# Gathering experts' tokens through a table of places: a routed MLP inside a four-layer kernel on one core

## Chip, cores and metric

One Trainium2 chip, one core of it in use. The metric is the device time of the kernel in microseconds, the median of several executions. The profile is one further execution, taken by the hardware profiler; the trace's times count from the first instruction of that execution.

## What is computed

The kernel runs a small network over 8 images of 192 channels and 16 x 16 places, that is 2048 tokens of 192 numbers: a delta-rule mixer, an expert MLP, a deformable convolution and a token-choosing mixture. The change lies in the expert MLP alone. Each token is normed, scored against 8 experts, sent to the two best, and the two results are mixed by their gates:

```python
router_logits = jnp.einsum('btc,ce->bte', x, w_gate)
router_probs = jax.nn.softmax(router_logits, axis=-1)
top_p, top_i = jax.lax.top_k(router_probs, K)            # K = 2 of NE = 8
top_p = top_p / jnp.sum(top_p, axis=-1, keepdims=True)
...
h = jax.nn.gelu(h, approximate=True)                     # h: 768 wide, of the chosen expert
...
o = jnp.einsum('btck,btk->btc', o, top_p)
...
t = t + _L0_ffn_ref(_ln_t(t), L0_ffn_w_fc, L0_ffn_w_proj, L0_ffn_w_gate)
```

## The kernel before

The program is a chain of stages. Each stage is a block in which the five engines run their own instruction lists and meet only at semaphores; at its end all engines meet at a barrier, the semaphores of the stage are cleared on GpSimd (line 91 in the helper), and the next block begins. Nothing of a later stage runs ahead of that barrier, apart from loads issued early.

Two stages matter. `route_experts` (tiles named `re_`) holds the 2048 tokens as 16 tiles of 128 rows, `NT` = 16, and works through them in B = 8 rounds of two tiles. In a round VectorE takes the statistics of the next pair and norms the present pair into `re_tn` (L114), GpSimd computes the reciprocal deviation `re_rs` between the two (L133), TensorE transposes the pair into `re_pC` (four transposes, L788), ScalarE copies that to `re_tC` (L775), and TensorE multiplies it with the router weights into `re_pG` (L793). Then VectorE alone turns the logits into places: the two best experts of each token, a running count by expert, and for each of the 4096 token-expert pairs a row number in a list in which each expert's tokens fill whole tiles of 128 rows. The row numbers are `conv_pos` (L869). GpSimd then writes each pair's normed token to its row of the list in DRAM, `tokens_by_expert`, with 32 indirect DMAs of 128 rows (L766). The list has 40 tiles, `NTI`, and SP fills it with zeros beforehand from a tile `re_zero` (L750). SP also loads the weights of all experts, `ffn_wf` and `ffn_wp`, and of the later convolution.

`expert_tiles` (tiles `et_`) runs 40 turns, one for each tile of 128 rows of the list: SP loads the tile into `et_xs` (L911), TensorE transposes it (L943), multiplies it with the first weights of the tile's expert (L952), ScalarE applies the GELU (L930), TensorE transposes the hidden values (L961) and multiplies them with the second weights (L969), VectorE copies the result to `et_ys` (L1000) and GpSimd stores it in `outputs_by_expert` (L919). The input tiles are double-buffered: the load of tile i waits until the transposes of tile i-2 are done. TensorE's list is written by hand so that the first product of tile i+1 stands between the two halves of tile i, and the transposes of tile i+2 at the end of turn i. The next stage gathers each token's two results back by `conv_pos`.

Of the kernel before, what the change touches and what calls it, by code (L numbers as in the profile page):

```python
# [30 lines left out]
NCH = L // CH  # L31
NE, HID = 8, 768
HJ = HID // P
NTI = 2 * NT + NE
TAPS = 9
OM = 3 * TAPS
OMP = 32
# [8 lines left out]
def bcast(ap, axis, n):  # L46

    shape = list(ap.shape)
    return ap.unsqueeze(axis).to_broadcast(shape[:axis] + [n] + shape[axis:])


def steps(eng, n, step):


    step(0, 0)
    with eng.Fori(0, n // 2 - 1) as c:
        step(2 * c + 1, 1)
        step(2 * c + 2, 0)
    step(n - 1, 1)
# [640 lines left out]
def route_experts(nc, io, k, f, cw, s_cw):  # L700


    with ExitStack() as ctx:
# [7 lines left out]
        zero = p.sb("zero", [P, C])  # L711
# [21 lines left out]
        pG = p.ps("pG", [P, 512])  # L733
        pP = p.ps("pP", [P, 512])
        pN = p.ps("pN", [P, 512])
        (s_c, s_one1, s_z, s_zd, s_stat, s_mv, s_ve, s_rstd, s_tn, s_tt, s_tc, s_lg, s_mx, s_sh, s_ex, s_top, s_den, s_idx, s_idf, s_rec,
         s_gate, s_one, s_both, s_cnt, s_cum, s_cmp, s_tl, s_tb, s_cmt, s_tef, s_te, s_pl, s_plb, s_sel, s_posf, s_pos, s_sc) = p.sems(
            "c one1 z zd stat mv ve rstd tn tt tc lg mx sh ex top den idx idf rec gate one both cnt cum cmp tl tb cmt tef te pl plb sel "
            "posf pos sc")
# [17 lines left out]
        @block.gpsimd  # L757
        def _(g):
            g.memset(zero[:], 0.0).then_inc(s_z, 1)
            steps(g, B, lambda b, x: rstd(g, b, w[x], k["mhalf"], s_ve, s_rstd))  # L760
            g.wait_ge(s_zd, 16)
            g.wait_ge(s_tn, 2 * B)
            g.wait_ge(s_pos, 1)
            for t in range(NT):
                for j in range(2):
                    g.indirect_dma_start(f["list"], bass.IndirectOffsetOnAxis(ap=f["pos"][:, t, j:j + 1], axis=0), tn[:, t, :], None,  # L766
                                         bounds_check=NTI * P - 1).then_inc(s_sc, 16)
            g.wait_ge(s_sc, 16 * 2 * NT)
# [12 lines left out]
        @block.tensor
        def _(pe):
            def step(b, x):
# [5 lines left out]
                last.then_inc(s_tt, 1)  # L789
                pe.wait_ge(s_tc, b + 1)  # L790
# [12 lines left out]
            pe.matmul(pP[:, 0:NT * NE], tri[:], both[:].rearrange("p t e -> p (t e)"), start=True, stop=True).then_inc(s_cnt, 1)  # L803
            pe.matmul(pN[:, 0:NT * NE], ones[:], both[:].rearrange("p t e -> p (t e)"), start=True, stop=True).then_inc(s_cnt, 1)

        @block.vector
        def _(v):
# [59 lines left out]
            v.tensor_reduce(posf[:], sel[:], AXX, ALU.add).then_inc(s_posf, 1)  # L867
            v.wait_ge(s_posf, 1)
            v.tensor_copy(f["pos"][:], posf[:]).then_inc(s_pos, 1)  # L869

            v.tensor_tensor(cmt[:], bcast(tnum[:], 2, NE - 1), bcast(tb[:, 1:NE], 1, NTI), ALU.is_ge).then_inc(s_cmt, 1)
            v.wait_ge(s_cmt, 1)
            v.tensor_reduce(tef[:], cmt[:], AXX, ALU.add).then_inc(s_tef, 1)
            v.wait_ge(s_tef, 1)
            v.tensor_copy(f["expert"][:], tef[0:1, :]).then_inc(s_te, 1)


def expert_tiles(nc, io, k, f):
# [3 lines left out]
    with ExitStack() as ctx:  # L882
# [15 lines left out]
        def pairs(eng, step):  # L898

            step(0, 0)  # L900
            with eng.Fori(0, NTI // 2 - 2) as c:
                step(2 * c + 1, 1)
                step(2 * c + 2, 0)
            for i in range(NTI - 3, NTI):
                step(i, i % 2)

        @block.sync
        def _(sp):
            def load(i, x):
                since(sp, s_tx, i - 1)  # L910
                sp.dma_start(xs[x][:], f["list"][ds(i * P, P), :]).then_inc(s_ld[x], 16)  # L911

            steps(sp, NTI, load)

        @block.gpsimd
        def _(g):
            def store(i, x):
                g.wait_ge(s_ys, i + 1)
                g.dma_start(f["back"][ds(i * P, P), :], ys[x][:]).then_inc(s_st[x], 16)  # L919

            steps(g, NTI, store)
            for x in range(2):
                g.wait_ge(s_st[x], 16 * NTI // 2)

        @block.scalar
        def _(act):
            def step(i, x):
                act.wait_ge(s_h, i + 1)
                since(act, s_th, i)
                nc.scalar.activation(hid[:].rearrange("p (a c) -> p a c", a=2), pH[:, :, 0:HW], ACT.Gelu_apprx_tanh).then_inc(s_gl, 1)  # L930

            steps(act, NTI, step)

        @block.tensor
        def _(pe):
# [1008 lines left out]
def program(nc, io, out, stages=99):  # L1944
    with ExitStack() as ctx:
# [27 lines left out]
        with ExitStack() as conv:  # L1973
            q = Pool(nc, conv, "conv")
            cw = {"wom": q.sb("wom", [HC, 2, TAPS, OMP]), "bom": q.sb("bom", [P, 1]), "sum4": q.sb("sum4", [P, OM]), "wd": q.sb("wd", [HC, 2, TAPS * C]),
                  "pb": q.sb("pb", [P, C]), "base": q.sb("base", [P, TPB, 2 * TAPS]), "grid": q.sb("grid", [P, SIDE])}
            (s_cw,) = q.sems("weights")
            f = {"gate": q.sb("gate", [P, NT, 2]), "pos": q.sb("pos", [P, NT, 2], U32),
                 "list": nc.dram_tensor("tokens_by_expert", (NTI * P, C), F32, kind="Internal").ap(),
                 "back": nc.dram_tensor("outputs_by_expert", (NTI * P, C), F32, kind="Internal").ap()}  # L1980
# [43 lines left out]
def layouts(a):  # L2024
# [78 lines left out]
```

## Time and profile before

| what | us |
|---|---|
| median of 3 executions | 1309.79 |
| their range | 1309.52 to 1310.66 |
| the profiled execution, its own time | 1307.08 |
| span of the trace (first to last instruction) | 1305.4 |
| TensorE busy in the span | 994.8 (76%) |
| VectorE busy | 612.4 (47%) |
| ScalarE busy | 403.9 (31%) |
| GpSimd busy | 160.3 (12%) |

The busy shares are averages over stages with different limits, so they say little about this change. The stretch to look at runs from about 314 us, where the routing stage begins, to about 654 us, where the convolution begins. The granted clock of TensorE in a view is a share of 2.4 GHz, so 0.50 is its lower level of 1.2 GHz.

### The profile page before, as it was taken

What the parts mean: (1) busy time and instruction counts of PE and PEld (TensorE: products, weight loads), DVE (VectorE), ACT (ScalarE), POOL (GpSimd) and SP (SyncE); (2) the same over time, 40 slices, a digit from 0 to 9 for tenths busy, and PEclk for the clock granted to TensorE, in tenths of its full rate; (3) what the DMA queues carried; (4) which work ended last, traced back from release to release, by engine and by line L of the source; (5) the groups of instructions that cost most, each with busy time, mean ns of one, the idle gap of its engine ahead of it and who ended that gap; (6) DMA issues with size and microseconds to landing.
All of it is one profiled execution on the core that took longest, in us unless ns stands there. A gap on an engine that the chain in (4) does not pass through costs nothing. (4 is left out here: it accounts for less than half of the span.)

```text
span 1305.4 us, 31977 instructions
## 1 busy us (share of the span) xinstructions
PE 994.8 (76%) x12650; PEld 780.7 (60%) x12651; DVE 612.4 (47%) x1344; ACT 403.9 (31%) x717; POOL 160.3 (12%) x178
## 2 busy tenths in 40 slices
PE   7847417776504999999759999999824289999997
PEld 5637416765402777777527777777723267777775
DVE  5644678996400232232244444443278544444433
ACT  3434326772100111111022222222221044555553
POOL 0000002442072100000041111100012000000000
PEclk9977757998555999999969999999955599999999
DMA  2111100003951110111010000000011000000000
GB/s 63 31 18 18 14 0 2 0 0 96 289 151 40 36 36 30 36 36 30 25 37 13 13 13 12 12 0 0 7 53 40 6 1 1 7 7 6 11 8 13
DMA packets 52229, 39.60 MB, mean 30 GB/s; under 512 B 31089, under 2 KB 47217, under 8 KB 51857
## 3 DMA queue, kind: packets, MB, share of 16 engines
q1 hardware_dynamic: 47186, 28.69, 8.3%
q0 software_dynamic: 4992, 10.23, 2.5%
q8 instruction: 32, 0.52, 0.2%
q14 instruction: 19, 0.16, 0.0%
HBM read 24.75 MB, written 12.58 MB: 29 GB/s over the span
## 5 line engine op out<-in xcount | busy, mean ns | idle before, releaser
L952 PE MATMUL et_pH<-ffn_wf,et_xT 96*128 x320 | 117.3, 511 | 3.8 <-DVE et_xT L992 0.6
L1665 PE MATMUL mx_pF<-mx_yC,all_w 97*128 97x256 f32 x384 | 97.6, 403 | 1.4 <-ACT mx_yC L1579 0.8
L1170 PE MATMUL dc_pY<-dc_yk,dc_sm 128*128 128x192 f32 x576 | 95.7, 328 | 0.7 <-ACT dc_sm L1109 0.7
L1170 PEld LDWEIGHTS dc_pY<-dc_yk,dc_sm 128*128 128x128 f32 x576 | 93.4, 190 | 3.8 <-issue 3.8
L1148 PE MATMUL dc_pK<-conv_wd,dc_tC 96*128 96x432 f32 x256 | 94.8, 529 | 0.0
L930 ACT ACTIVATE et_hid<-et_pH 128x768 f32<-128x768 f32 x40 | 32.4, 811 | 200.5 <-PE et_pH L952 200.5
L1880 DVE TENSOR_REDUCE mx_nmz<-mx_pS 128x8 f32<-128x2048 f32 x24 | 55.0, 2293 | 83.4 <-PE mx_pS L1710 83.3
L1000 DVE COPY et_ys<-et_pO 128x192 f32<-128x192 f32 x40 | 14.3, 358 | 157.7 <-PE et_pO L969 157.7
L1665 PEld LDWEIGHTS mx_pF<-mx_yC,all_w 97*128 97x128 f32 x384 | 73.3, 198 | 23.6 <-issue 8.8
L969 PEld LDWEIGHTS et_pO<-ffn_wp,et_hT 128*128 128x128 f32 x480 | 80.2, 190 | 11.7 <-issue 1.4
L952 PEld LDWEIGHTS et_pH<-ffn_wf,et_xT 96*128 96x128 f32 x320 | 59.3, 195 | 46.3 <-issue 15.7
L969 PE MATMUL et_pO<-ffn_wp,et_hT 128*128 x480 | 84.7, 326 | 1.1 <-DVE et_hT L997 1.1
L1148 PEld LDWEIGHTS dc_pK<-conv_wd,dc_tC 96*128 96x128 f32 x256 | 48.1, 190 | 41.3 <-issue 41.3
L382 POOL TENSOR_TENSOR dc_nMp<-delta_nM,all_bp 96x768 f32<-96x768 f32 x16 | 40.0, 2501 | 197.5 <-SPq L525 135.4
L943 PE MATMUL et_pX<-all_ident,et_xs 128*96 128x128 f32 x80 | 15.8, 280 | 56.3 <-DMA et_xs<-tokens_by_expert 56.3
L1606 ACT ACTIVATE mx_pe<-mx_pS 128x1024 f32<-128x1024 f32 x48 | 46.5, 1021 | 33.8 <-PE mx_pS L1726 33.6
L1238 DVE TENSOR_TENSOR conv_y<-dc_pY,conv_pb 128x384 f32<-128x384 f32 (+1 forms) x8 | 4.5, 558 | 109.6 <-PE dc_pY L1170 109.6
L1100 ACT COPY dc_yk<-dc_pK 128x432 f32<-128x432 f32 x64 | 33.2, 518 | 61.9 <-PE dc_pK L1148 61.9
L919 POOL DMA_DIRECT2D outputs_by_expert<-et_ys x40 | 21.7, 542 | 224.0 <-DVE et_ys L1000 224.0
L943 PEld LDWEIGHTS et_pX<-all_ident,et_xs 128*96 128x96 f32 x80 | 10.2, 129 | 58.7 <-issue 57.3
L992 DVE COPY et_xT<-et_pX 96x256 f32<-96x256 f32 x40 | 16.4, 410 | 54.9 <-PE et_pX L943 54.9
L997 DVE COPY et_hT<-et_pT 128x768 f32<-128x768 f32 x40 | 38.3, 957 | 7.3 <-PE et_pT L961 5.5
(273 smaller groups left out, 1901.7 us busy)
## 6 DMA issues: line engine op xcount, KB each, us to landing
ffn_wf<-in_wf SPq DMA_DIRECT2D x8, 576.0 KB, 17.0
ffn_wp<-in_wp SPq DMA_DIRECT2D x8, 576.0 KB, 17.0
tokens_by_expert<-re_zero SPq DMA_DIRECT2D x1, 3840.0 KB, 14.7
et_xs<-tokens_by_expert SPq DMA_DIRECT2D x40, 96.0 KB, 1.9
outputs_by_expert<-et_ys POOLq DMA_DIRECT2D x40, 96.0 KB, 1.9
dp_xs<-in_x SPq DMA_DIRECT2D x8, 192.0 KB, 2.6
delta_V<-delta_Vt SPq DMA_DIRECT2D x96, 16.0 KB
out<-mx_yo SPq DMA_DIRECT2D x8, 192.0 KB, 2.1
```

Of the source, the lines that this page charges most:

```text
L382: return eng.tensor_tensor(out[:].rearrange("p g (h i) -> p g h i", h=blocks), bcast(src, 2, blocks), bcast(mask[:].rearrange("p (h i) -> ...
L930: nc.scalar.activation(hid[:].rearrange("p (a c) -> p a c", a=2), pH[:, :, 0:HW], ACT.Gelu_apprx_tanh).then_inc(s_gl, 1)
L943: last = pe.transpose(x3[:, h, :], xs[x][:, h * HC:(h + 1) * HC], k["ident"][:])
L952: last = pe.matmul(pH[:, a, 0:HW], xT[x][:, h, :], f["wf"][:, h, ds(e, 1), a * HW:(a + 1) * HW].rearrange("p e c -> p (e c)"), start=h == ...
L969: last = pe.matmul(pO[x][:, 0:C], hT[:, j // 3, j % 3, :], f["wp"][:, ds(e, 1), j, :].rearrange("p e c -> p (e c)"), start=j == 0, stop=j ...
L997: v.tensor_copy(hT[:], pT[:, :, 0:3, :]).then_inc(s_ht, 1)
L1100: nc.scalar.copy(yk[:, t, q * QK:(q + 1) * QK], pK[q % 2][:, 0:QK]).then_inc(s_yk, 1)
L1148: last = pe.matmul(pK[q % 2][:, 0:QK], tC[:, h, t * P:(t + 1) * P], wd[:, h, q * QK:(q + 1) * QK], start=h == 0, stop=h == 1)
L1170: last = pe.matmul(y3[:, t, :], sm[:, q, t * P:(t + 1) * P], yk[:, q % 2, (q // 2) * C:(q // 2 + 1) * C], start=q == 0, stop=q == NK - 1)
L1606: last = nc.scalar.activation(pe_[:, 2 * a:2 * a + 2, :, :], pS[:, 2 * a:2 * a + 2, :, :], ACT.Exp)
L1665: last = pe.matmul(bank[:, a, :], w1[:, h, col + a * P:col + (a + 1) * P], yC[x][:, h, :], start=h == 0, stop=h == 1)
L1880: v.tensor_reduce(nmz[:, :, :, 0].rearrange("p t q -> p q t"), pS[:], AXX, ALU.max, negate=True).then_inc(s_nm, 1)
```

## The change

Instead of writing tokens into a padded list, the changed kernel writes the normed tokens once, in their own order, to DRAM (`tokens`, one DMA for each of the 8 rounds, on GpSimd's queue, between the rounds' norms). The list is replaced by a table: for each row of each tile, the number of the token that belongs there (`conv_slot`, 128 x 39). It is built on chip. Each row number is cut into its tile (upper bits) and its row in the tile (lower 7 bits); VectorE writes both as one-hot rows (`re_ish`, 39 wide and multiplied by the token's number, and `re_isl`, 128 wide), and TensorE sums 32 products of the two into `re_pI`, the even ones in the rows 0 to 38 and the odd ones in the rows 64 to 102. ScalarE copies both parts to `re_owner`, one more product adds and turns them, and VectorE writes the table. In `expert_tiles` GpSimd then gathers each tile's rows with an indirect DMA through the table, and SP stores the results. The zeroed list and the 32 scatters are gone. The list has 39 tiles in place of 40, since 4096 pairs of 8 experts fill at most 32 + 7 tiles. Last, in the routing rounds TensorE transposes the tokens of the next round ahead of the logits of the present one.

```diff
-NTI = 2 * NT + NE
+NTI = 2 * NT + NE - 1
+HI = 64
...
         @block.sync
...
-            sp.wait_ge(s_z, 1)
-            sp.dma_start(f["list"].rearrange("(t p) c -> p t c", p=P), bcast(zero[:], 1, NTI)).then_inc(s_zd, 16)
+            for dst, name in ((low, "low"), (ident2, "ident2"), (number, "number")):
+                sp.dma_start(dst[:], io[name]).then_inc(s_hn, 16)
...
         @block.gpsimd
...
-            steps(g, B, lambda b, x: rstd(g, b, w[x], k["mhalf"], s_ve, s_rstd))
-            g.wait_ge(s_zd, 16)
-            g.wait_ge(s_tn, 2 * B)
-            g.wait_ge(s_pos, 1)
-            for t in range(NT):
-                for j in range(2):
-                    g.indirect_dma_start(f["list"], bass.IndirectOffsetOnAxis(ap=f["pos"][:, t, j:j + 1], axis=0), tn[:, t, :], None,
-                                         bounds_check=NTI * P - 1).then_inc(s_sc, 16)
-            g.wait_ge(s_sc, 16 * 2 * NT)
+            def step(b, x):
+                rstd(g, b, w[x], k["mhalf"], s_ve, s_rstd)
+                g.wait_ge(s_tn, 2 * b + 2)
+                g.dma_start(f["tok"][ds(b * TPB * P, TPB * P), :].rearrange("(t p) c -> p t c", p=P),
+                            tn[:, ds(2 * b, 2), :]).then_inc(s_tok, 16)
+
+            steps(g, B, step)
+            g.wait_ge(s_tok, 16 * B)
...
         @block.scalar
...
+            act.wait_ge(s_in, 1)
+            act.wait_ge(s_z, 1)
+            for q in range(2):
+                nc.scalar.copy(owner[HI * q:HI * q + NTI, :], pI[HI * q:HI * q + NTI, :]).then_inc(s_ow, 1)
...
         @block.tensor
...
+            channel_major(0, 0)
             pe.wait_ge(s_c, 16 * 5)
             for b in range(B):
-                step(b, b % 2)
+                if b + 1 < B:
+                    channel_major(b + 1, (b + 1) % 2)
+                logits(b, b % 2)
...
+            for n in range(2 * NT):
+                q, quarter = n % 2, n // (NT // 2)
+                pe.wait_ge(s_isl, quarter + 1)
+                pe.wait_ge(s_ish, 2)
+                last = pe.matmul(pI[HI * q:HI * q + NTI, :], ish[:, n, :], isl[:, n, :], start=n < 2, stop=n >= 2 * NT - 2)
+            last.then_inc(s_in, 1)
+            pe.wait_ge(s_ow, 2)
+            pe.matmul(pS[:], owner[:], ident2[:], start=True, stop=True).then_inc(s_sl, 1)
...
             v.tensor_copy(f["pos"][:], posf[:]).then_inc(s_pos, 1)
+            v.wait_ge(s_pos, 1)
+            pos = f["pos"][:].rearrange("p t j -> p (t j)")
+            v.tensor_scalar(cut[:, 0, :], pos, P - 1, None, ALU.bitwise_and).then_inc(s_cut, 1)
+            v.tensor_scalar(cut[:, 1, :], pos, 7, None, ALU.logical_shift_right).then_inc(s_cut, 1)
...
+            v.tensor_tensor(ish[:], bcast(tnum[:], 1, 2 * NT), bcast(cuf[:, 1, :], 2, NTI), ALU.is_equal).then_inc(s_ish, 1)
...
+            v.tensor_tensor(ish4, ish4, bcast(number[:], 2, 2 * NTI), ALU.mult).then_inc(s_ish, 1)
+            for n in range(4):
+                part = slice(n * NT // 2, (n + 1) * NT // 2)
+                v.tensor_tensor(isl[:, part, :], bcast(low[:], 1, NT // 2), bcast(cuf[:, 0, part], 2, P), ALU.is_equal).then_inc(s_isl, 1)
...
+            v.wait_ge(s_sl, 1)
+            v.tensor_copy(f["slot"][:], pS[:])
...
 def expert_tiles(nc, io, k, f):
...
         @block.sync
...
-            def load(i, x):
-                since(sp, s_tx, i - 1)
-                sp.dma_start(xs[x][:], f["list"][ds(i * P, P), :]).then_inc(s_ld[x], 16)
...
+            def store(i, x):
+                sp.wait_ge(s_ys, i + 1)
+                sp.dma_start(f["back"][ds(i * P, P), :], ys[x][:]).then_inc(s_st[x], 16)
...
         @block.gpsimd
...
-            def store(i, x):
-                g.wait_ge(s_ys, i + 1)
-                g.dma_start(f["back"][ds(i * P, P), :], ys[x][:]).then_inc(s_st[x], 16)
...
+            for i in range(NTI):
+                x = i % 2
+                if i >= 2:
+                    g.wait_ge(s_tx, i - 1)
+                    g.wait_ge(s_ld[x], 16 * (i // 2))
+                g.indirect_dma_start(xs[x][:], None, f["tok"], bass.IndirectOffsetOnAxis(ap=f["slot"][:, i:i + 1], axis=0),
+                                     bounds_check=NT * P - 1).then_inc(s_ld[x], 16)
```

On TensorE, the first rounds of the routing stage before the change (`re_pC` is written by the transposes, `re_pG` by the logits; the numbers behind the names are the two buffers):

```order
L788 MATMUL re_pC0<-all_ident,re_tn 96x128 x4
L793 MATMUL re_pG<-re_wg,re_tC0 128x8 x4
L788 MATMUL re_pC1<-all_ident,re_tn 96x128 x4
L793 MATMUL re_pG<-re_wg,re_tC1 128x8 x4
L788 MATMUL re_pC0<-all_ident,re_tn 96x128 x4
```

On the same engine, the same place of the changed kernel:

```order
L802 MATMUL re_pC0<-all_ident,re_tn 96x128 x4
L802 MATMUL re_pC1<-all_ident,re_tn 96x128 x4
L809 MATMUL re_pG<-re_wg,re_tC0 128x8 x4
L802 MATMUL re_pC0<-all_ident,re_tn 96x128 x4
L809 MATMUL re_pG<-re_wg,re_tC1 128x8 x4
```

The logits of a round now stand behind the transposes of the next round.

On GpSimd, the end of the routing stage and the first store of the tile stage before the change (`re1_rs` is the last round's norm; the rows between the two DMAs are the end of the stage):

```order
L133 TENSOR_TENSOR re1_rs<-re1_ve,all_mhalf 128x2
L766 DMA tokens_by_expert<-re_tn,conv_pos 5120x192 x32
L703 UNCONDITIONAL_BRANCH
L90 ISA
L915 UNCONDITIONAL_BRANCH
L919 DMA outputs_by_expert<-et_ys0 128x192
```

On GpSimd, the same place of the changed kernel:

```order
L134 TENSOR_TENSOR re1_rs<-re1_ve,all_mhalf 128x2
L774 DMA tokens<-re_tn 128x2x192
L704 UNCONDITIONAL_BRANCH
L91 ISA
L963 UNCONDITIONAL_BRANCH
L970 DMA et_xs0<-tokens,conv_slot 128x192
L970 DMA et_xs1<-tokens,conv_slot 128x192
```

The 32 scatters are gone from the end of the stage, a store of tokens stands behind this round's norm as behind every other round's, and the gathers open the next stage.

## Rows read from the trace of the kernel before

**Rows 1.** Windows: stretch, us; busy PE, PEld, DVE, ACT, POOL; granted clock, DMA share, GB/s.

```profile
313.80:345.70 31.90, 22.54 (x96) 18.86 (x96) 13.23 (x65) 5.93 (x9) 6.11 (x9) 0.51 0.94 272
360.90:407.00 46.10, 0.00 (x0) 0.00 (x0) 0.06 (x1) 0.01 (x1) 31.39 (x32) 0.50 0.39 116
407.00:648.90 241.90, 231.86 (x1120) 175.98 (x1120) 65.83 (x120) 33.70 (x41) 21.69 (x40) 0.97 0.11 33
```

**Rows 2.** Tile `re_tn`: the scatters (ns min/median/max, first and last start), and their landing.

```profile
L766 POOL DMA_INDIRECT tokens_by_expert<-re_tn,conv_pos x32: 969/973/1232, 361.0 to 400.9; - x32
...
DMA to landing us min/median/max: 2.3/2.3/9.1
```

**Rows 3.** Timeline (start, us, engine, line): places ready, first load and first product of tiles.

```profile
359.74 0.18 DVE L869 CAST conv_pos<-re_posf 128x32 uint32<-128x32 f32 x1
...
406.98 23.18 SPq L911 DMA_DIRECT2D et_xs<-tokens_by_expert  x6
...
409.05 0.64 PE L943 MATMUL et_pX<-all_ident,et_xs 128*96 128x128 f32 x2 [56.34 <-DMA et_xs<-tokens_by_expert]
```

**Rows 4.** Timeline, routing rounds on TensorE: the first transposes, the last logits.

```profile
317.48 1.09 PE L788 MATMUL re_pC<-all_ident,re_tn 128*96 128x128 f32 x4 [7.10 <-DMA re_tnum<-in_tnum]
...
343.72 1.88 PE L793 MATMUL re_pG<-re_wg,re_tC 96*128 96x8 f32 x8 [0.67 <-ACT re_tC L775]
```

**Rows 5.** Timeline: norm of round 0 on VectorE, `re_rs` of a later round on GpSimd.

```profile
316.01 0.66 DVE L114 TENSOR_SCALAR re_tn<-all_X,re_mv,re_rs 128x192 f32<-128x192 f32 x2
...
318.22 0.69 POOL L133 TENSOR_TENSOR re_rs<-re_ve,all_mhalf 128x2 f32<-128x2 f32 x1 [1.28 <-DVE re_ve L107]
```

**Rows 6.** Timeline, the last two stores of the tiles and the next stage's first instruction.

```profile
642.32 0.36 DVE L1000 COPY et_ys<-et_pO 128x192 f32<-128x192 f32 x1 [3.83 <-PE et_pO L969]
...
643.34 0.54 POOL L919 DMA_DIRECT2D outputs_by_expert<-et_ys  x1 [5.11 <-DVE et_ys L1000]
...
646.32 0.36 DVE L1000 COPY et_ys<-et_pO 128x192 f32<-128x192 f32 x1 [2.39 <-PE et_pO L969]
646.98 0.54 POOL L919 DMA_DIRECT2D outputs_by_expert<-et_ys  x1 [3.10 <-DVE et_ys L1000]
653.60 0.63 POOL L1052 MEMSET dc_tP<- 96x648 f32 x1 [6.08 <-POOLq L91]
```

**Rows 7.** Tile `outputs_by_expert`: all stores (ns min/median/max, first and last start).

```profile
L919 POOL DMA_DIRECT2D outputs_by_expert<-et_ys x40: 539/539/610, 424.5 to 647.0; - x40
```

**Rows 8.** Groups by line: a one-hot product on VectorE (busy us, mean ns).

```profile
L840 DVE TENSOR_TENSOR re_one<-re_iota,re_idf 128x256 f32<-128x256 f32 x1 | 0.4, 426 | 0.0
```

**Rows 9.** Timeline: a wide VectorE product, a ScalarE copy, a TensorE product at 1.2 GHz.

```profile
295.41 1.74 DVE L382 TENSOR_TENSOR dc_nbKd<-delta_nbK,all_bd 96x1536 f32<-96x1536 f32 x1
...
301.16 0.32 ACT L614 COPY delta_Vt<-dc_pO 128x192 f32<-128x192 f32 x1 [1.20 <-PE dc_pO L645]
...
352.08 0.64 PE L804 MATMUL re_pN<-re_both,re_ones 128*128 128x128 f32 x2
```

**Rows 10.** Chain that ended last: 16 products in quarters of the array, 16 in all of it.

```profile
1057.15 1.00 PE mx_pN L1735 x16
...
1102.32 3.46 PE mx_pF L1665 x16
```

**Rows 11.** DMA issues: KB each (plain ones), median us from issue to landing.

```profile
et_xs<-tokens_by_expert SPq DMA_DIRECT2D x40, 96.0 KB, 1.9
outputs_by_expert<-et_ys POOLq DMA_DIRECT2D x40, 96.0 KB, 1.9
dc_got<-outputs_by_expert,conv_pos POOLq DMA_INDIRECT x32, 2.7
```

**Rows 12.** Waits: a stage that began behind a stage without DMAs.

```profile
DVE re_ones L817 <- PEq L91: 1.7, 1, 1.7
```

**Rows 13.** Tile `ffn_wp`: weight loads (ns min/median/max, first and last start), and their landing.

```profile
L753 SPq DMA_DIRECT2D ffn_wp<-in_wp x8: 593/1034/2830, 326.5 to 342.9; - x8
...
DMA to landing us min/median/max: 8.7/17.0/22.3
```

More of the change, by code:

```diff
@@ L710, in route_experts @@
         ones = p.sb("ones", [P, P])
-        zero = p.sb("zero", [P, C])
+        low = p.sb("low", [P, P])
+        ident2 = p.sb("ident2", [P, NTI])
+        number = p.sb("number", [P, NT])
+        cut = p.sb("cut", [P, 2, 2 * NT], U32)
+        cuf = p.sb("cuf", [P, 2, 2 * NT])
+        isl = p.sb("isl", [P, 2 * NT, P])
+        ish = p.sb("ish", [P, 2 * NT, NTI])
+        owner = p.sb("owner", [P, P])
         w = [norm_buffers(Pool(nc, ctx, f"re{x}")) for x in range(2)]
@@ L735, in route_experts @@
         pN = p.ps("pN", [P, 512])
[L736 to L739, printed above, removed]
+        pI = p.ps("pI", [P, P])
+        pS = p.ps("pS", [P, NTI])
+        (s_c, s_one1, s_z, s_stat, s_mv, s_ve, s_rstd, s_tn, s_tt, s_tc, s_lg, s_mx, s_sh, s_ex, s_top, s_den, s_idx, s_idf, s_rec,
+         s_gate, s_one, s_both, s_cnt, s_cum, s_cmp, s_tl, s_tb, s_cmt, s_tef, s_te, s_pl, s_plb, s_sel, s_posf, s_pos, s_cut, s_cuf, s_isl, s_ish, s_hn, s_in, s_ow, s_sl, s_tok) = p.sems(
+            "c one1 z stat mv ve rstd tn tt tc lg mx sh ex top den idx idf rec gate one both cnt cum cmp tl tb cmt tef te pl plb sel "
+            "posf pos cut cuf isl ish hn in ow sl tok")
         lg3 = pG[:, 0:NT * NE].rearrange("p (t e) -> p t e", t=NT)
@@ L758, in _ @@
         def _(g):
[L759 to L768 removed]
+            g.memset(owner[:], 0.0).then_inc(s_z, 1)
+            def step(b, x):
[5 more added lines that the diff above has]
+            g.wait_ge(s_tok, 16 * B)
         @block.scalar
@@ L789, in step, with logits @@
                 last.then_inc(s_tt, 1)
+            def logits(b, x):
                 pe.wait_ge(s_tc, b + 1)
@@ L869, in _ @@
             v.tensor_copy(f["pos"][:], posf[:]).then_inc(s_pos, 1)
+            v.wait_ge(s_pos, 1)
+            pos = f["pos"][:].rearrange("p t j -> p (t j)")
+            v.tensor_scalar(cut[:, 0, :], pos, P - 1, None, ALU.bitwise_and).then_inc(s_cut, 1)
+            v.tensor_scalar(cut[:, 1, :], pos, 7, None, ALU.logical_shift_right).then_inc(s_cut, 1)
+            v.wait_ge(s_cut, 2)
+            v.tensor_copy(cuf[:], cut[:]).then_inc(s_cuf, 1)
+            v.wait_ge(s_cuf, 1)
+            v.wait_ge(s_hn, 16 * 3)
+            v.tensor_tensor(ish[:], bcast(tnum[:], 1, 2 * NT), bcast(cuf[:, 1, :], 2, NTI), ALU.is_equal).then_inc(s_ish, 1)
+            v.wait_ge(s_ish, 1)
+            ish4 = ish[:].rearrange("p (t j) h -> p t (j h)", j=2)
+            v.tensor_tensor(ish4, ish4, bcast(number[:], 2, 2 * NTI), ALU.mult).then_inc(s_ish, 1)
+            for n in range(4):
+                part = slice(n * NT // 2, (n + 1) * NT // 2)
+                v.tensor_tensor(isl[:, part, :], bcast(low[:], 1, NT // 2), bcast(cuf[:, 0, part], 2, P), ALU.is_equal).then_inc(s_isl, 1)
             v.tensor_tensor(cmt[:], bcast(tnum[:], 2, NE - 1), bcast(tb[:, 1:NE], 1, NTI), ALU.is_ge).then_inc(s_cmt, 1)
@@ L900, in pairs @@
             step(0, 0)
-            with eng.Fori(0, NTI // 2 - 2) as c:
+            n = (NTI - 3) // 2
+            with eng.Fori(0, n) as c:
                 step(2 * c + 1, 1)
                 step(2 * c + 2, 0)
-            for i in range(NTI - 3, NTI):
+            for i in range(2 * n + 1, NTI):
                 step(i, i % 2)
@@ L908, in _ @@
         def _(sp):
-            def load(i, x):
-                since(sp, s_tx, i - 1)
-                sp.dma_start(xs[x][:], f["list"][ds(i * P, P), :]).then_inc(s_ld[x], 16)
-            steps(sp, NTI, load)
+            def store(i, x):
+                sp.wait_ge(s_ys, i + 1)
+                sp.dma_start(f["back"][ds(i * P, P), :], ys[x][:]).then_inc(s_st[x], 16)
+            pairs(sp, store)
+            for x in range(2):
+                sp.wait_ge(s_st[x], 16 * ((NTI + 1 - x) // 2))
         @block.gpsimd
         def _(g):
-            def store(i, x):
-                g.wait_ge(s_ys, i + 1)
-                g.dma_start(f["back"][ds(i * P, P), :], ys[x][:]).then_inc(s_st[x], 16)
-            steps(g, NTI, store)
-            for x in range(2):
-                g.wait_ge(s_st[x], 16 * NTI // 2)
+            for i in range(NTI):
[5 more added lines that the diff above has]
+                                     bounds_check=NT * P - 1).then_inc(s_ld[x], 16)
         @block.scalar
@@ L930, in step @@
                 nc.scalar.activation(hid[:].rearrange("p (a c) -> p a c", a=2), pH[:, :, 0:HW], ACT.Gelu_apprx_tanh).then_inc(s_gl, 1)
-            steps(act, NTI, step)
+            pairs(act, step)
         @block.tensor
@@ L1978, in program @@
             f = {"gate": q.sb("gate", [P, NT, 2]), "pos": q.sb("pos", [P, NT, 2], U32),
-                 "list": nc.dram_tensor("tokens_by_expert", (NTI * P, C), F32, kind="Internal").ap(),
+                 "slot": q.sb("slot", [P, NTI], U32),
+                 "tok": nc.dram_tensor("tokens", (NT * P, C), F32, kind="Internal").ap(),
                  "back": nc.dram_tensor("outputs_by_expert", (NTI * P, C), F32, kind="Internal").ap()}
@@ L2043, in layouts @@
         "thr": np.tile(np.arange(NT, dtype=np.float32) * P, (P, 1)),
+        "low": np.tile(np.arange(P, dtype=np.float32), (P, 1)),
+        "ident2": np.tile(np.eye(HI, dtype=np.float32)[:, :NTI], (2, 1)),
+        "number": (np.arange(NT)[None, :] * P + np.arange(P)[:, None]).astype(np.float32),
         "tnum": np.tile(np.arange(NTI, dtype=np.float32), (P, 1)),
```

2 lines of the change are left out of this document (1 added, 1 removed).

## The prediction

> **What bounds the kernel now.** I read the windows first, then the timeline at their edges, then the tiles and groups. The windows [rows 1] divide the expert MLP into three stretches. In the routing rounds TensorE is busy 22.5 of 31.9 us at a granted clock of 0.51, that is 1.2 GHz. From 360.9 to 407.0 us TensorE does nothing and VectorE almost nothing; only GpSimd works. From 407.0 to 648.9 us TensorE is busy 231.9 of 241.9 us at 0.97: the tile stage is TensorE's own. So the middle stretch is the expensive one. The reader is to see in [rows 2] what fills it: 32 scatters issued from 361.0 to 400.9 us, one per 1.28 us, each some 0.97 us of GpSimd's time. In [rows 3] the places are ready at 359.92 us (359.74 + 0.18), the first load is issued at 406.98 us, and the first transposes start at 409.05 us, after 56.3 us of idleness put down to that load. Between places and first tile lie 49.1 us in which the program waits for GpSimd's issues, a barrier and one load.
>
> The tile stage stores a tile every (647.0 - 424.5) / 39 = 5.71 us [rows 7].
>
> **Part 1: turns ahead of the logits.** Eight rounds last from 317.48 us to the end of the last logits at 343.72 + 1.88 = 345.60 us [rows 4], 3.51 us each. Each contains 0.67 us in which TensorE waits for ScalarE's copy between transposes and logits [rows 4]. With the next transposes put between them that copy is covered, so a round costs TensorE 3.51 - 0.67 = 2.84 us. The logits of round 0 now stand behind the transposes of round 1, which need the norm of round 1, and that one now comes later: GpSimd issues the tokens' store of round 0 between two norms. What is queued behind that wait on GpSimd is the next `re_rs`, and VectorE's next norm waits for it. A turn of this ring is the norm, 0.66 us, and `re_rs`, 0.69 us [rows 5], the delay from VectorE's end to the start of a store on GpSimd, 0.30 us (646.98 - 646.68) to 0.66 us (643.34 - 642.68) [rows 6], and the store's issue. A store of 128 rows took 0.54 us [rows 7]; this one has 256 rows, so 0.54 to 1.08 us. With 0.1 us of handovers: 2.3 to 3.2 us. I take 2.75 us, the middle, as nothing shows whether issue time follows rows. Round 0's norm ends at 316.67 us [rows 5], round 1's at 319.4 us. TensorE then needs seven times 2.84 us and the last logits, 1.88 us: 341.2 us, 4.4 us earlier than before. At a ring of 3.2 us the last norm ends at 339.1 us, and 1.09 us of transposes and two logits of 1.8 us end at 343.8 us, 2.6 us worse.
>
> The wait for five constants, which holds TensorE until 317.48 us [rows 4], moves behind the first transposes and ends before its place is reached. Three constants more on SP's queue are loaded ahead of the weights, and the zeroed list leaves it. The stores of tokens land long before the gathers read them; one under a busy queue took up to 9.1 us [rows 2], and more than 30 us lie between.
>
> **Part 2: places to table.** The chain on VectorE from logits to places is the same 359.92 - 345.60 = 14.3 us, so places come at 355.5 us. Then three small operations at about 0.18 us (the cast in [rows 3]). For the products, 256 elements took 0.426 us [rows 8] and 1536 took 1.74 us [rows 9], 1.03 ns an element; hence 1.45 us each for the two of 1248, and 1.22 us for the first quarter of 1024. With handovers TensorE may begin 4.8 us behind the places. Its 32 products are 64 passes of 128 columns. At 1.2 GHz, where TensorE stood here, two passes took 0.64 us, of which one alone is 0.42 us [rows 9], so one follows the other after 0.22 us: 14 us if all follow one another. But even and odd products write different halves of the array. No products of that shape are in this trace; the nearest are products in quarters, 16 passes of 256 columns in 1.00 us, against 3.46 us for 16 passes of 256 columns over the whole array, both at full clock [rows 10]: four quarters work nearly four at once. So I take two at once, 7.0 us and 0.2 us for the end, and keep 14 us as the upper bound. The later quarters of `re_isl` come every 1.2 us and stay ahead. Then ScalarE's two copies (0.32 us for the first [rows 9], by estimate 0.2 us more for the second, which is queued behind it), the turning product (0.64 us) and VectorE's copy (0.18 us), 1.5 us with handovers. The table stands 4.8 + 7.2 + 1.5 = 13.5 us behind the places. ScalarE, which waits here, has nothing behind it before the stage's end; VectorE's three operations on the tiles' experts run under TensorE's products and cost nothing (about 1 us without that cover).
>
> The Trainium skill has a price for the missing shape: by TensorEngine Tiling (Array Packing), section Tiling Modes, two tiles of 128 x 64 work in parallel, so the sum by the page is the same 7 us and not 14; no run here shows that shape yet.
>
> **Part 3: the handover.** Before, the last scatter lands about 400.9 + 2.3 = 403.2 us [rows 2], and the first load comes 3.8 us later [rows 3]. Behind a stage without DMAs it took 1.7 us [rows 12]. Now GpSimd's DMAs are long done and a VectorE copy ends the stage: I take 2.5 us, 1.7 and 3.8 being the ends. Then a gather: 2.7 us from issue to landing in the nearest kind [rows 11], 2.8 us with the handover, against 2.07 us before. First transposes: 355.5 + 13.5 + 2.5 + 2.8 = 374.3 us, against 409.05 us: **34.8 us** gained, the 4.4 us of part 1 among them. The weights can't be late: their last load was issued by 342.9 us and landed within 22.3 us [rows 13], by 365.2 us, and SP's queue is now shorter by the list.
>
> The Trainium skill speaks against this move: DMA: Bandwidth & Descriptors, section Latency and other measured facts, gives a first byte of about 0.6 us for SP's path and about 1 us for GpSimd's, so by the page a gather would be 0.4 us later than a load and the gain 0.3 us larger than by the rows; 0.8 us is what the rows show, and the sum keeps it.
>
> **Part 4: the tile stage.** One tile fewer: **5.7 us** [rows 7]. The other 39 gathers cost nothing: gather i is released by the transposes of tile i-2 and needed two turns later, 11.4 us, and takes about 0.3 us to start and 2.7 us to land. Without that cover each would cost 3.0 us less what remains. The stores on SP have two turns as well. At the end of the stage the last store lands at 646.98 + 1.9 = 648.9 us [rows 6, 11] and the next stage begins 4.7 us later; with the store on SP this may shrink towards 1.7 us. I take no gain and keep 3 us for the lower end.
>
> **Sum** for the profiled execution: 1307.08 - 34.8 - 5.7 = 1266.6 us. Its median is 2.7 us above it (1309.79): 1269.3 us, which I round to 1269 us.
>
> **Rivals.**
> (a) The halves of the array don't work at once: 14 us in place of 7, 1276 us. For it, that the trace lacks the shape; against it, the quarters [rows 10].
> (b) TensorE's clock rises. In the rounds it was granted 0.51 though TensorE was busy 71% of the time, and 0.97 in the dense tile stage [rows 1]; now rounds and products are denser. At full clock GpSimd's ring sets the rounds: last norm at 316.67 + 7 x 2.75 = 335.9 us, then half of 4.7 us, 338.3 us instead of 341.2; and the 32 products cost 3.5 us less. 1263 us. Against it, the rounds keep the same thin logits of 8 columns.
> (c) GpSimd's ring takes 3.2 us or more: 1272 us and above.
> (d) Slower: the gathers can't keep pace. Place: GpSimd's queue, where each gather waits for the transposes of the tile before last. A turn is then half of start, landing and transposes. It exceeds 5.71 us once a landing takes more than about 10 us, and cancels the 40.5 us once a turn costs 1.04 us more, at about 12.5 us. At 13.5 us a turn is 7.25 us, 39 of them give 60 us back, and the kernel takes 1329 us. For it, only that a scatter once took 9.1 us [rows 2], in a stretch with the DMA engines full; in the tile stage they are at 0.11 [rows 1].
> (e) The change moves the wait instead of removing it, for example to the weights: 365.2 us is the latest by the rows, which the table at 369.0 us passes; at 10 us later than that, 1270 us.
>
> **Numbers.** As worked out 0.60; (a) 0.16; (b) 0.11; (c) 0.07; (d) 0.03; (e) 0.03. The forecast is 1269 us. Low end: (b) with the shortest handovers, 1263 - 0.8 - 3 = 1259 us, with the rounding of the terms 1258 us. High end: (a) with the slow ring and the long handover, 1276 + 2.6 + 1.3 = 1280 us. All but (d) end far below before, so faster by more than 0.2% (2.6 us, about what a measurement can tell from no change) 0.94; within it 0.02; slower 0.04.
>
> **What would show it.** Right: the last logits near 341 us, products on `re_pI` of some 7 us beginning 4.8 us behind the places, the first transposes of tiles near 374 us, stores 5.71 us apart, 38 intervals. Wrong: `re_pI` lasting 14 us; TensorE waiting in the rounds for `re_tn`; a granted clock above 0.5 before the tile stage; transposes of tiles that wait for `et_xs` after the first two; a handover as long as before, which would say that it does not hang on GpSimd's scatters.

## The result, and the profile after

The changed kernel takes 1261.86 us (median of 4 runs, 1260.70 to 1263.36) against 1309.65 us for the kernel before on the same chip (4 runs, 1304.97 to 1310.66): a ratio of 0.962, interval 0.958 to 0.966. Forecast were 1269 us and a range of 1258 to 1280. The time lies in the range, 7 us below the forecast, and the trace tells where these 7 us are. The profiled execution took 1260.7 us, its span 1258.7.

The stages ahead of the routing and behind the tiles are the same in both kernels, yet the routing stage's first instruction came at 313.87 us before and at 316.35 us after, and the stages behind took 1.7 us less. So the stage itself is measured from that instruction (call it S) to the first of the next stage, the `dc_tP` memset: 653.60 - 313.87 = 339.73 us before, 608.64 - 316.35 = 292.29 us after, 47.4 us gained where the terms said 40.5.

Windows of the changed kernel, columns as in [rows 1]: rounds, products on `re_pI`, start of the tiles, the other tiles.

```profile
316.30:344.70 28.40, 20.77 (x96) 19.66 (x96) 13.97 (x65) 5.94 (x9) 12.14 (x17) 0.51 0.90 273
363.60:369.40 5.80, 5.75 (x64) 5.49 (x64) 4.37 (x6) 0.00 (x0) 0.00 (x0) 0.64 0.19 34
375.40:389.30 13.90, 12.57 (x46) 8.06 (x46) 2.48 (x5) 1.62 (x2) 2.02 (x2) 0.78 0.08 21
389.30:606.00 216.70, 211.72 (x1047) 162.26 (x1046) 61.73 (x112) 30.02 (x37) 35.37 (x35) 1.00 0.12 33
```

And the window of the kernel before that answers to the third, from its first transposes to its first store:

```profile
409.00:424.50 15.50, 14.37 (x46) 9.28 (x46) 2.48 (x5) 1.62 (x2) 0.03 (x1) 0.64 0.06 16
```

The 46 us in which TensorE did nothing [rows 1] have gone; it now idles 11.9 us ahead of the products and 5.0 us ahead of the first tile. The granted clock stayed at 0.51 in the rounds, as before, but rose on the way through the products (0.64) and was 0.78, not 0.64, at the start of the tiles.

Timeline of the changed kernel in the rounds, answering [rows 4, 5]: start, duration, engine, line, and in brackets the wait and what ended it.

```profile
319.22 1.09 PE L802 MATMUL re_pC<-all_ident,re_tn 128*96 128x128 f32 x4 [6.37 <-DVE re_tn L115]
...
324.52 0.67 DVE L115 TENSOR_SCALAR re_tn<-all_X,re_mv,re_rs  x2 [0.91 <-POOL re_rs L134]
325.33 1.06 PE L802 MATMUL re_pC<-all_ident,re_tn 128*96 128x128 f32 x4 [0.54 <-DVE re_tn L115]
325.91 0.74 POOL L774 DMA_DIRECT2D tokens<-re_tn  x1 [1.52 <-DVE re_tn L115]
326.67 0.72 POOL L134 TENSOR_TENSOR re_rs<-re_ve,all_mhalf 128x2 f32<-128x2 f32 x1
327.59 0.67 DVE L115 TENSOR_SCALAR re_tn<-all_X,re_mv,re_rs  x2 [0.76 <-POOL re_rs L134]
```

This is the ring of part 1: norm at 324.52, store issued at 325.91, `re_rs` behind it at 326.67, next norm at 327.59, 3.07 us later. TensorE waits 0.54 us for the norm, the sign named as wrong. The first norm starts at 318.50 us and the last logits end at 341.20 + 3.42 = 344.62 us, 28.27 us behind S against 31.73 before: 3.5 us gained.

Timeline from the places to the first tile, answering [rows 3]:

```profile
358.77 0.18 DVE L897 CAST conv_pos<-re_posf 128x32 uint32<-128x32 f32 x1
...
363.65 5.75 PE L829 MATMUL re_pI<-re_isl,re_ish 128*39 128x128 f32 x64 [11.92 <-DVE re_isl L912]
...
369.44 0.55 ACT L793 COPY re_owner<-re_pI 39x128 f32<-39x128 f32 x2 [23.71 <-PE re_pI L829]
...
370.04 0.41 PE L832 MATMUL re_pS<-re_ident,re_owner 128*128 128x39 f32 x2 [0.63 <-ACT re_owner L793]
370.49 0.20 DVE L920 CAST conv_slot<-re_pS 128x39 uint32<-128x39 f32 x1 [2.45 <-PE re_pS L832]
...
372.52 1.14 POOL L970 DMA_INDIRECT et_xs<-tokens,conv_slot  x1 [31.28 <-issue]
...
375.44 0.63 PE L991 MATMUL et_pX<-all_ident,et_xs 128*96 128x128 f32 x2 [4.98 <-DMA et_xs<-tokens,conv_slot]
```

The places are ready at 358.95 us, the table 11.74 us later, the first gather 1.83 us behind the table, the first transposes 2.92 us behind the gather: 16.5 us in all, where there were 49.1 us.

Tile `outputs_by_expert`, answering [rows 7], and the timeline of the stage's end, answering [rows 6]:

```profile
L957 SPq DMA_DIRECT2D outputs_by_expert<-et_ys x39: 332/332/354, 388.9 to 605.7; - x39
...
DMA to landing us min/median/max: 1.6/1.6/3.9
```

```profile
605.31 0.36 DVE L1048 COPY et_ys<-et_pO 128x192 f32<-128x192 f32 x1 [2.39 <-PE et_pO L1017]
605.70 0.34 SPq L957 DMA_DIRECT2D outputs_by_expert<-et_ys  x1
608.64 0.63 POOL L1100 MEMSET dc_tP<- 96x648 f32 x1 [22.60 <-POOLq L92]
```

(605.7 - 388.9) / 38 = 5.71 us a tile, as before. But from the last store to the next stage it is 2.94 us, where [rows 6] have 653.60 - 646.98 = 6.62 us.

### The profile page after: what moved, and what is told of

It is laid out like the page before. It is cut to its first block and busy times, and to the rows that moved or that the text cites. A ratio compares the mean times of both kernels' runs of the same rounds, so it can differ in the third digit from the quotient of the medians.

```text
span 1258.7 us, 31962 instructions
## 1 busy us (share of the span) xinstructions
PE 992.1 (79%) x12688; PEld 782.0 (62%) x12689; DVE 619.4 (49%) x1351; ACT 403.9 (32%) x718; POOL 152.8 (12%) x153
## 5 line engine op out<-in xcount | busy, mean ns | idle before, releaser
L1000 PE MATMUL et_pH<-ffn_wf,et_xT 96*128 x312 | 113.2, 507 | 3.7 <-DVE et_xT L1040 0.6
L970 POOL DMA_INDIRECT et_xs<-tokens,conv_slot x39 | 39.6, 1015 | 205.2 <-PE et_pX L991 171.8
L1276 DVE TENSOR_TENSOR dc_smp<-dc_hat 128x2304 f32<-128x2304 f32 x16 | 40.2, 2556 | 0.8
L597 ACT ACTIVATE dc_Td<-delta_LT,all_bd 96x256 f32 (+1 forms) x96 | 39.8, 493 | 0.7 <-PEq L92 0.7
L454 PE MATMUL db_pK<-db_kq,db_bKd 32*32 32x48 f32 x1536 | 32.3, 232 | 7.4 <-ACT db_kq L431 4.0
```

What stands on the lines that cost most here:

```text
L597: last = nc.scalar.activation(bdT[:, :, h * CH:(h + 1) * CH], chunk("T", n), ACT.Copy, scale=k["bd"][:, h * CH:h * CH + 1])
L970: g.indirect_dma_start(xs[x][:], None, f["tok"], bass.IndirectOffsetOnAxis(ap=f["slot"][:, i:i + 1], axis=0), bounds_check=NT * P - 1).the ...
L1000: last = pe.matmul(pH[:, a, 0:HW], xT[x][:, h, :], f["wf"][:, h, ds(e, 1), a * HW:(a + 1) * HW].rearrange("p e c -> p (e c)"), start=h == ...
L1276: v.tensor_tensor(smp[t][:], bcast(h5[:, t, :, 0, :], 3, SIDE), bcast(h5[:, t, :, 1, :], 2, SIDE), ALU.mult).then_inc(s_smp, 1)
```

## The experiments

Single totals can't tell edits of some 3 us apart: in the profiles S itself lies between 313.9 and 319.7 us, though all kernels are the same up to there. So each of the following is read from S or from an edge nearby. Even so, the changed kernel's own two profiles differ by 1.2 us from S to `dc_tP` (292.29 and, below, 293.45 us), so a stage time that differs by about 1 us says nothing.

**The end of the stage.** The changed kernel with the last tile's store alone given back to GpSimd, behind its gathers.

```
-            pairs(sp, store)
+            ... all stores but the last
 (GpSimd, behind its gathers)
+            g.wait_ge(s_ys, NTI)
+            g.dma_start(f["back"][ds((NTI - 1) * P, P), :], ys[0][:])
```

> The changed kernel with one edit: the store of the last tile alone is issued by GpSimd, which also waits for it; the other 38 stay on SP. Theory: the stage change behind the tiles is long when its last DMA is GpSimd's own, so from the last store's issue to the next stage's first instruction it takes 6.6 us again (before 6.62, changed 2.94), and the kernel is some 3.7 us slower. Rival: the shorter stage change has another cause, for example that GpSimd's queue was idle for long; then about 3 us as in the changed kernel, plus at most the 0.3 us by which a store starts later on GpSimd.

Timeline of this run, the same place:

```profile
604.74 0.36 DVE L1054 COPY et_ys<-et_pO 128x192 f32<-128x192 f32 x1 [2.39 <-PE et_pO L1023]
605.40 0.60 POOL L976 DMA_DIRECT2D outputs_by_expert<-et_ys  x1 [19.94 <-DVE et_ys L1054]
612.03 0.63 POOL L1106 MEMSET dc_tP<- 96x648 f32 x1 [6.03 <-SPq L1070]
```

It takes 6.63 us from issue to the next stage: one store on GpSimd brings the whole of it back. From S to `dc_tP` it is 296.57 us, 4.3 more than the changed kernel; the total was 1268.61 us, one run. The store also starts 0.30 us behind VectorE's copy, where SP's starts 0.03 us behind. The reverse, the kernel before with its tiles' stores on SP:

```
 @block.sync:    load(0), load(1), then for each i:
+                load(i + 2); store(i)
-@block.gpsimd:  steps(g, NTI, store)
```

> The kernel before with one edit: SP issues the tiles' stores as well as their loads, and waits for them; GpSimd has nothing to do in the tile stage. Theory: without a last DMA of GpSimd's the stage change behind the tiles takes 2.9 us from the last store's issue to the next stage's first instruction, in place of 6.62, and the store starts at once: 4 us faster. The stage change ahead of the tiles, behind the scatters, stays at 3.8 us from the last landing. Rival: the length belongs to GpSimd's gathers that begin the next stage, or to the stores' landing; then 6.3 us or more.

```profile
649.75 0.36 DVE L1003 COPY et_ys<-et_pO 128x192 f32<-128x192 f32 x1 [2.39 <-PE et_pO L972]
650.14 0.33 SPq L915 DMA_DIRECT2D outputs_by_expert<-et_ys  x1
653.11 0.63 POOL L1055 MEMSET dc_tP<- 96x648 f32 x1 [247.97 <-SPq L1019]
```

Here it takes 2.97 us. The stage ahead of it, which still ends with GpSimd's scatters, kept its handover: the last scatter is issued at 404.2 us, the first load follows at 410.2 us, 3.8 us behind the landing. From S the stage took 336.13 us, 3.6 us less than before. The total does not show it (1311.88 against 1312.09 us, one run each): against the profile of before S came 3.1 us later, and from `dc_tP` to the span's end it took 656.8 us instead of 651.8, in stages that are the same in both.

The rows also show what lies between the landing and the barrier: `DRAIN`, the instruction with which an engine closes its part of a stage. GpSimd's own (POOLq is its queue; ns min/median/max, start), in this order: the kernel before, tiles (40 stores) and routing (32 scatters); half the scatters, routing (16); the changed kernel, routing (8 stores); the last store on GpSimd, tiles (39 gathers and this store); stores on SP, tiles (none):

```profile
L882 POOLq DRAIN  x1: 3325/3325/3325, 649.1 to 649.1; - x1
L703 POOLq DRAIN  x1: 2667/2667/2667, 403.4 to 403.4; - x1
L703 POOLq DRAIN  x1: 1366/1366/1366, 388.9 to 388.9; - x1
L704 POOLq DRAIN  x1: 712/712/712, 347.5 to 347.5; - x1
L927 POOLq DRAIN  x1: 3332/3332/3332, 607.6 to 607.6; - x1
L882 POOLq DRAIN  x1: 40/40/40, 410.2 to 410.2; - x1
```

In the kernel before it begins behind the landing at 648.9 us and lasts 3.33 us; with a landing 0.3 us slower than SP's that is the whole difference. In these rows it lasts some 0.08 us for each DMA that GpSimd issued in the stage. So the one store of the first run did not cost 3.7 us by itself: it put the `DRAIN` of 40 DMAs behind the last landing. In the changed kernel that `DRAIN` begins at 584.8 us, takes 5.66 us with the last gather inside it, and ends 15 us ahead of the last store. Why it lasts that long is not shown, and the count is not all of it (2.56 us in an earlier stage in which GpSimd issued no DMA). No run has the last store alone on a GpSimd that issued nothing else, and none parts the engine that issues the last DMA from the one that waits for it.

**The scatters.** The kernel before with 16 of its 32 scatters; the rows of the second experts stay zero.

```
-                for j in range(2):
+                for j in range(1):
-            g.wait_ge(s_sc, 16 * 2 * NT)
+            g.wait_ge(s_sc, 16 * NT)
```

> The kernel before with 16 of its 32 scatters left out (the rows of each token's second expert stay zero in the list). Theory: the wait between places and tiles is GpSimd's issue time, 1.28 us a scatter, so the first load comes 16 x 1.28 = 20.4 us sooner, 26.8 us behind the places in place of 47.1, and the time falls by 20.4 us to about 1289 us. Rival: the wait is for data under way, the zeroed list and the weights; then the first load comes less than 10 us sooner.

Tiles `re_tn` and `et_xs` of this run:

```profile
L766 POOL DMA_INDIRECT tokens_by_expert<-re_tn,conv_pos x16: 969/973/1232, 366.9 to 386.4; - x16
```

```profile
L911 SPq DMA_DIRECT2D et_xs<-tokens_by_expert x40: 328/333/343, 391.1 to 607.7; - x40
```

The first load comes 25.3 us behind the places (365.8 us), against 47.1: 21.8 us sooner. The issues make 20.4 us of it, 1.28 us each as expected: from the first to the last it takes 19.5 us in place of 39.9. The rest is GpSimd's `DRAIN`, 1.37 us after 16 scatters and 2.67 us after 32. The idle stretch was GpSimd's issues, one after the other. From S to `dc_tP` it is 316.19 us, 23.5 less than before: the last 1.7 us lie at the start of the tiles, where first transposes to first store took 13.7 us at a granted clock of 0.79, against 15.4 us. The total went from 1313.89 to 1289.38 us, one run each.

**The halves of the array.** All products on one half; ScalarE then copies one part in place of two:

```
-  pe.matmul(pI[HI * q:HI * q + NTI, :], ..., start=n < 2, stop=n >= 2 * NT - 2)
+  pe.matmul(pI[0:NTI, :], ..., start=n == 0, stop=n == 2 * NT - 1)
```

> The changed kernel with all 32 one-hot products in one half of the array, one accumulation, and one copy by ScalarE in place of two. Theory: the two halves work at once, so here 64 passes follow one another; at the clock of the changed kernel, which rose some 4 us into the products, that is 4.1 us at 0.22 us a pass and the other 45 passes at 0.11 us: 9 us in place of 5.75, and first transposes of tiles 3 us later. Rival: halves share the array's time and only the clock made the products short; then 5.75 us as before.

```profile
L829 PE MATMUL re_pI<-re_isl,re_ish x64: 272/273/434, 362.6 to 372.3; 128*39 128x128 f32 x64
```

```profile
362.60:372.60 10.00, 9.99 (x64) 9.10 (x64) 4.29 (x6) 0.00 (x0) 0.00 (x0) 0.71 0.12 24
```

The products take 10.0 us from 362.6 us on, where they took 5.75 and 9 were expected, and the first transposes come 20.5 us behind the places against 16.5. Mean granted clocks were 0.71 and 0.64; at equal clock the ratio is 10.0 x 0.71 / (5.75 x 0.64) = 1.9. From S to `dc_tP` it is 296.63 us, 4.3 more than the changed kernel (total 1265.80 us, one run). The halves work at once. The Trainium skill, TensorEngine Tiling (Array Packing), section Tiling Modes, says that tiles work independently in parallel; this run agrees, with 1.9 of the possible 2.

**The rounds.** Two kernels with one edit each: the tokens' stores moved from GpSimd to ScalarE, behind its copy of the same round, and the turns put back to their old order.

```
 (GpSimd)  -  g.wait_ge(s_tn, 2 * b + 2); g.dma_start(f["tok"]...)
 (ScalarE) +  act.wait_ge(s_tn, 2 * b + 2); act.dma_start(f["tok"]...)
```

> The changed kernel with the eight stores of tokens on ScalarE's queue, behind its copy of the round, in place of GpSimd's. Theory: the ring of norm, store and reciprocal deviation sets the rounds at 3.01 us; without the store in it a turn is VectorE's own 2.1 us, TensorE's 2.8 us set the rounds, and TensorE no longer waits for the norms; from the first transposes to the last logits 23 us in place of 25.4, the kernel 2.3 us faster. Rival: TensorE or ScalarE's issue sets the rounds as much; then 25.4 us or more, and no gain.

```profile
324.71 1.06 PE L799 MATMUL re_pC<-all_ident,re_tn 128*96 128x128 f32 x4 [1.14 <-DVE re_tn L115]
325.56 1.72 PE L806 MATMUL re_pG<-re_wg,re_tC 96*128 96x8 f32 x8
327.13 1.07 PE L799 MATMUL re_pC<-all_ident,re_tn 128*96 128x128 f32 x4
...
340.12 3.42 PE L806 MATMUL re_pG<-re_wg,re_tC 96*128 96x8 f32 x16
```

Behind the second transposes TensorE waits for no norm, and a round takes 2.42 us (327.13 - 324.71). First transposes (322.48) to the end of the logits: 21.06 us against 25.40. From S to `dc_tP` it is 288.95 us, 3.3 less than the changed kernel; the other 1.0 us went again behind the rounds (products 6.34 us in place of 5.75, first transposes to first store 13.7 in place of 13.4), no more than the changed kernel's own spread. The total, 1261.93 us in one run, hides the gain, as S came at 319.62 us.

```
-            channel_major(0, 0)
...
-                if b + 1 < B: channel_major(b + 1, (b + 1) % 2)
+                channel_major(b, b % 2)
                 logits(b, b % 2)
```

> The changed kernel with TensorE's rounds in the order of before: transposes, then the logits of the same round. Theory: a round is again 3.51 us, longer than the norms' ring of 3.01 us, so that from the first transposes to the last logits it takes 8 x 3.51 = 28.1 us in place of 25.4, and the first transposes of tiles come 2.7 us later behind the start of the stage. Rival: the ring sets the rounds in either order; then 25.5 us at most, and turning the order was worth nothing here.

```profile
320.87 1.09 PE L802 MATMUL re_pC<-all_ident,re_tn 128*96 128x128 f32 x4 [7.17 <-DMA re_tnum<-in_tnum]
322.63 1.88 PE L809 MATMUL re_pG<-re_wg,re_tC 96*128 96x8 f32 x8 [0.67 <-ACT re_tC L785]
...
347.12 1.88 PE L809 MATMUL re_pG<-re_wg,re_tC 96*128 96x8 f32 x8 [0.67 <-ACT re_tC L785]
```

It takes 28.1 us from first transposes to last logits, and the wait for ScalarE is back. From S to the first tile it is 62.8 us against 59.1: the turns ahead are worth 3.7 us, of which 2.7 lie in the rounds and 0.8 in the wait for the constants (first transposes 3.67 us behind S, against 2.87). The total was 1267.28 us, one run.

**The clock.** Products whose results nobody reads, 32 ahead of those on `re_pI` and 12 ahead of the first tile, while TensorE waits.

```
+            for n in range(32): pe.matmul(pC[0][:, 0, 0:P], k["ident"][:, 0:HC], k["ident"][:], ...)
...
+            for n in range(12): pe.matmul(pT[:, 0, 0, :], k["ident"][:], k["ident"][:], ...)
```

> The changed kernel with filler products on TensorE whose results nobody reads: 32 between the counts and the one-hot products, while TensorE waits for VectorE, and 12 at the start of the tile stage, while it waits for the first tile. Theory: the clock is then at its upper level in both places; the one-hot products take as long as VectorE's quarters and one quarter's products, 4.4 us in place of 5.75, and from the first transposes of tiles to the first store it takes 11 us in place of 13.4: 3.7 us in all. Rival: the clock does not stay up over the waits between, or the fillers end late; then no gain, or up to 2 us lost.

Windows of this run, products and start of the tiles:

```profile
361.50:367.30 5.80, 5.58 (x64) 5.15 (x64) 4.45 (x7) 0.04 (x1) 0.00 (x0) 0.71 0.29 64
373.80:384.70 10.90, 9.51 (x45) 6.56 (x44) 2.14 (x5) 1.62 (x2) 2.02 (x2) 1.00 0.08 20
```

At the tiles it did what was expected: granted clock 1.00, 10.9 us to the first store instead of 13.4. At the products it nearly failed: 5.6 us at 0.71. The fillers had raised the clock (1.00 from 352.4 to 362.5 us), but it fell about 1 us into the products and was 0.64 over the rest of them. From S the stage took 290.22 us, 2.1 less than the changed kernel. The total was 1260.94 us, one run.

**Both together**, stores on ScalarE and filler products, and the changed kernel again beside it, 6 runs each:

> Both edits on the changed kernel: the stores of tokens on ScalarE's queue, and the filler products. The first alone took 4.3 us off the rounds in the trace. Theory: the two gains are at different places and add up: 4 us in the rounds and 3.7 us by the clock, some 7 us, or 0.6%, below the changed kernel on the same chip. Rival: the fillers change nothing or cost time; then 3 to 4 us below it, or none.

> The changed kernel itself, beside the version with both edits on the same chip. Both theories: 0.962 of the kernel before within 0.3%, and the same stage times as in its first profile from the start of the routing stage on, 59.1 us to the first transposes of tiles, while the time ahead of that stage may differ by some us.

Windows of the combined kernel, in the products and at the start of the tiles:

```profile
359.50:364.30 4.80, 4.67 (x64) 4.00 (x64) 4.35 (x6) 0.06 (x1) 0.00 (x0) 1.00 1.03 238
370.40:383.00 12.60, 11.21 (x44) 7.32 (x45) 2.15 (x5) 1.62 (x2) 2.04 (x2) 0.86 0.09 23
```

The rounds kept their gain of 4.3 us (21.06 us); the products took 4.7 us in place of 5.75, and first transposes to first store 12.6 in place of 13.4, so the fillers gave 1.9 us of the 3.7 expected.

Medians: 1259.20 us (1256.16 to 1261.21) and 1262.13 us (1261.16 to 1265.49); ratios to the kernel before on that chip (1311.84 us, 11 runs) 0.960 (0.957 to 0.963) and 0.963 (0.960 to 0.967). The intervals overlap: 2.9 us better in the medians, not shown to be better, where 7 us were expected. In the profiles the stage takes 286.22 us against 293.45, 7.2 less, but only 6.1 less than the 292.29 of the changed kernel's first profile: in its second the products took 6.57 us, and the first transposes came 60.0 us behind S, not the expected 59.1. S came 2.7 us later in the combined kernel's profile and from `dc_tP` to the span's end it took 1.8 us longer (654.3 and 652.5 us). Whether the latter follows from the edit or is part of the spread that all eleven profiles show there (650.1 to 656.8 us) is not settled.

## Why the prediction came out as it did

The mechanism stood: GpSimd's issues filled the stretch (half of them, half the stretch), and the table costs 12 us in their place. The sizes of four terms did not.

| Term | predicted gain, us | measured, us |
|---|---|---|
| rounds | 4.4 | 3.5 |
| logits to places | 0 | 0 |
| places to first transposes of tiles | 30.4 | 32.6 |
| first transposes to first store | 0 | 2.0 |
| one tile fewer | 5.7 | 5.7 |
| last store to next stage | 0 | 3.7 |
| sum | 40.5 | 47.4 |

The sum's 6.9 us too little are the 5.9 us by which 1260.7 lies under 1266.6: the untouched stages took 0.8 us more and what lies outside the span 0.3 us more.

1. **Part 4, the end of the tile stage, is the step that missed by most.** "I take no gain and keep 3 us" was wrong by 3.7 us. The rows had it: 4.7 us behind GpSimd's last landing, 3.8 us behind the scatters' [rows 2, 3], 1.7 us where no DMA ended the stage [rows 12]. Both experiments give 6.6 us from issue to the next stage where GpSimd issued the last store and 2.9 to 3.0 where SP did, and the rows name what lies between: GpSimd's `DRAIN`, 3.33 us behind 40 stores and 2.67 us behind 32 scatters, which is also most of why 4.7 is longer than 3.8. The first two rows had it on the path, the last did not; that difference should have been taken as the value, not as the bound.

2. **The start of the tile stage** was taken at nothing and gave 2.0 us. Of that, 0.3 us are the first store's earlier start on SP; the rest goes with the clock. Its first products ran at 0.64 before, behind 56.3 us of idleness, and at 0.78 after, behind 5.0 us; with filler products at 1.00, and 2.5 us shorter again. The prediction had no term for the clock here. That it comes up sooner because TensorE idled for less is not shown: with half the scatters, behind 34.5 us, it was 0.79.

3. **Part 2, the table**: 11.7 us for 13.5. The begin (4.7 for 4.8) and the tail (1.3 for 1.5) are as worked out; the products took 5.75 for 7.2. Two halves at once is right; the clock, reckoned at 1.2 GHz throughout, rose on the way. That is a piece of rival (b), which had named this product and the rounds: the rounds stayed at 0.51. A clock above 0.5 ahead of the tile stage was also a sign named as wrong, and it came here. Rival (a) is what the run on one half shows, and did not come.

4. **Part 1, the rounds**: the ring was taken at 2.75 us and is (339.54 - 318.50) / 7 = 3.01 us. Of its members the norm (0.67), `re_rs` (0.72) and the issue (0.74, in the range of 0.54 to 1.08) are near; the delay behind VectorE is 0.72 us in the row at 325.91, over the 0.66 from [rows 6]. So GpSimd set the rounds, halfway to rival (c), and with the store on ScalarE they take 2.42 us. This also shows TensorE's own turn, 2.84 by the prediction, as too long: it subtracted the wait and kept two ends, which next to other work are covered (logits start 0.85 us behind the start of transposes that last 1.06).

5. **Part 3, the handover**: 1.83 us for 2.5; a stage that ends with a VectorE copy is nearly as good as the row with no DMA [rows 12]. Of the 3.8 us before, 2.67 were GpSimd's `DRAIN` behind the scatters; now it is over at 348.2 us, long ahead of the table. The gather was right: 2.92 us for 2.8. Here the Trainium skill's figures (DMA: Bandwidth & Descriptors, Latency and other measured facts) would by estimate have made it 0.4 us slower than SP's load; it is 0.85 us (2.92 against 2.07), so the trace differs there, while the tiles' stores, the same rows from either engine, land in 1.6 us from SP and 1.9 from GpSimd, which is near it.

Rival (d) is out: gathers land in 2.6 to 3.8 us, TensorE waited for one only ahead of the first tile, and tiles stayed 5.71 us apart. Rival (e) is out too: no wait for weights.

## What to carry to other kernels

Where one engine issues DMAs one by one ahead of a barrier, price the stretch by its issues (1.3 us each here), and ask whether an index table worked out on the idle engines lets the DMAs move under later work. Look at what ends a stage: where GpSimd has issued many DMAs in it, its `DRAIN` (3.33 us after 40 here) should not stand behind the last landing; giving the tiles' stores to SP took 3.6 us off the stage of the kernel before. And look at the granted clock where dense work begins: here it gave 1.7 us that no wait explains.

## What the runs showed that was not expected

- Where GpSimd issued the tile stage's last store, the next stage begins 6.6 us behind the issue (the kernel before, the one with half the scatters, the one with the last store on GpSimd); with SP as issuer it is 2.9 to 3.0 us in all others. Behind scatters, from the last issue to the next stage's first load, it is 6.1 us after 32 and 4.8 us after 16.
- At the end of the routing and tile stages GpSimd's `DRAIN` lasted 0.04 us after no DMA, 0.71 after 8, 1.37 after 16, 2.67 after 32 and 3.33 after 40.
- GpSimd's issue does not double with the rows: 0.54 us for 128, 0.74 us for 256; a gather of 128 rows took 1.01 us, a scatter 0.97.
- With the same filler products the granted clock stayed at 1.00 through the products in one kernel and fell during them in another (0.71 over all of them). Why is open.
- S, the end of work that is the same in all kernels, varies by 5.8 us between profiles.
